# Scale and shift of a normed attention result: from GpSimd to fused VectorE steps, with a new order of the tail

## What was changed

The scale and shift, four GpSimd operations on each half of a group (subtract the mean, times gamma, times the root, plus beta), become two VectorE steps for each sequence: (o - mean) * gamma, and (that) * root + beta. The four semaphores between the two engines go, with VectorE's wait on `tail_read` before it overwrites `o_tok`. Stage "cm" moves from the end of its slot to right behind the scores. The nine pieces of the tail get new slots, and in phase 3 new places, as do the next group's norm ("ln") and the square of relu ("kact").

```diff
-RANK = {"xt": -1, "tail": 2, "affine": 10, "ss": 1, "mt": 1.1, ..., "bo": 0, "cm": 9}
-TAIL = (14, 14, 15, 18, 18, 18, 19, 19, 20)
-AFFINE, OUTPUT = (14, 14, 15, 15, 16, 16, 17, 17), 21
+RANK = {"xt": -1, "tail": 2, "affine": 2, "cm": 1.05, "ss": 1, "mt": 1.1, ..., "bo": 0}
+TAIL = [(14, ("tail", 0)), (14, ("tail", 1)), (14, ("affine", 0, 0)), (15, ("affine", 0, 1)), (15, ("tail", 2)),
+        (15, ("affine", 1, 0)), (16, ("affine", 1, 1)), (16, ("tail", 3)), (17, ("tail", 4)), (17, ("tail", 5)),
+        (18, ("tail", 6)), (19, ("tail", 7)), (20, ("tail", 8))]
+OUTPUT = 21
...
-        affine = [("affine", k, half, 0) for k in range(4) for half in range(2)]
+        first, second = ([("affine", k, half, 0) for half in range(2)] for k in range(2))
+        inner = turned(3) + [("r", 0), ("r", 1), ("diff",), ("kact",)]
         if part == "first":
-            return (tail[0:2] + [("k", 0), ("k", 1)] + turned(3) + tail[2:3] + [("diff",)] + affine
-                    + [("r", 0), ("r", 1), ("kact",), ("mix",)] + ln + [("vv", 0), ("vv", 1)])
+            return (tail[0:2] + first + [("k", 0), ("k", 1)] + inner + tail[2:3] + second + [("mix",), ("vv", 0), ("vv", 1)]
+                    + tail[3:5] + ln[0:2] + tail[5:7] + ln[2:3])
         if part == "second":
-            return ([("k", 0), ("k", 1)] + turned(3) + [("diff",)] + tail[3:9] + [("r", 0), ("r", 1), ("kact",), ("mix",)]
-                    + [("vv", 0), ("vv", 1), ("oqt", 0), ("woq", 0, 0), ("woq", 1, 0)] + ln)
+            return ([("k", 0), ("k", 1)] + inner + tail[7:8] + [("mix",)] + tail[8:9] + [("vv", 0), ("vv", 1)]
+                    + [("oqt", 0), ("woq", 0, 0), ("woq", 1, 0)] + ln)
...
-                    elif stage == "affine":          # GpSimd
-                        if k == 0:
-                            pool.wait_ge(tail_mean, st.tailed(n) + 1)
-                            pool.tensor_tensor(o2, o_tok[:, two], mvt[:, two, 0:1].to_broadcast(shape), ALU.subtract
-                                               ).then_inc(tail_read, 1)
...
-                        if ph == 2 and st.part in ("loop", "third", "last") and b == 0:
-                            dve.wait_ge(tail_read, 2 * i)
...
+                    elif stage == "affine":          # VectorE
+                        k, half, n = at
+                        dve.drain()
+                        if (k, half) == (0, 0):
+                            dve.wait_ge(w_in["rows"], 16 * 4)
+                        for b in (2 * half, 2 * half + 1):
+                            if k == 0:
+                                stt(o_norm[:, b, :], o_tok[:, b, :], mvt[:, b, 0:1], rows[:, 0], ALU.subtract, ALU.mult)
+                            else:
+                                stt(o_norm[:, b, :], o_norm[:, b, :], rstdt[:, b:b + 1], rows[:, 1], ALU.mult, ALU.add)
...
-                            dve.drain().then_inc(tail_rstd, 1)
+                            dve.drain()
                         elif k == 3:
-                            dve.wait_ge(tail_affine, 2 * (st.tailed(n) + 1))
                             mean_square(qst, o_norm)
```

More of the change, by code:

```diff
@@ L98, in gate @@
     return [("gate", k) for k in range(GATES.get(phase, 0))]
-RANK = {"xt": -1, "tail": 2, "affine": 10, "ss": 1, "mt": 1.1, "kv": 1.2, "q": 1.3, "qk": 1.3, "vp": 1.5, "kt": 1.4, "av": 1.6,
-        "to": 1.7, "xa": 1.8, "ts": 1.8, "ot": 1.8, "wo": 1.9, "oqt": 0.5, "woq": 1.95, "bo": 0, "cm": 9}
-TAIL = (14, 14, 15, 18, 18, 18, 19, 19, 20)
-AFFINE, OUTPUT = (14, 14, 15, 15, 16, 16, 17, 17), 21
+RANK = {"xt": -1, "tail": 2, "affine": 2, "cm": 1.05, "ss": 1, "mt": 1.1, "kv": 1.2, "q": 1.3, "qk": 1.3, "vp": 1.5, "kt": 1.4, "av": 1.6,
+        "to": 1.7, "xa": 1.8, "ts": 1.8, "ot": 1.8, "wo": 1.9, "oqt": 0.5, "woq": 1.95, "bo": 0}
+TAIL = [(14, ("tail", 0)), (14, ("tail", 1)), (14, ("affine", 0, 0)), (15, ("affine", 0, 1)), (15, ("tail", 2)),
+        (15, ("affine", 1, 0)), (16, ("affine", 1, 1)), (16, ("tail", 3)), (17, ("tail", 4)), (17, ("tail", 5)),
+        (18, ("tail", 6)), (19, ("tail", 7)), (20, ("tail", 8))]
+OUTPUT = 21
 def attention(phase, part, following):
@@ L135, in attention @@
     if phase == 2:
[L136 to L139, removed]
+        for slot, stage in TAIL:
+            at(slot, *stage)
         at(OUTPUT, "oqt")
@@ L708, in flamingo_kernel @@
         shift_ready, xn_made = sem("shift_ready"), sem("xn_made")
-        tail_mean, tail_read = sem("tail_mean"), sem("tail_read")
-        tail_rstd, tail_affine = sem("tail_rstd"), sem("tail_affine")
         side_ready, side_read = sem("side_ready"), sem("side_read")
@@ L1032, in _ @@
                         pool_quantise(st, at)
-                    elif stage == "affine":
[L1035 to L1038, removed]
-                        if k == 0:
-                            pool.wait_ge(tail_mean, st.tailed(n) + 1)
-                            pool.tensor_tensor(o2, o_tok[:, two], mvt[:, two, 0:1].to_broadcast(shape), ALU.subtract
-                                               ).then_inc(tail_read, 1)
[L1043 to L1052, removed]
                     elif stage == "bo":
@@ L2137, in _ @@
                             for b in range(GB):
-                                ins = dve.bn_aggr(mvt[:, b, :], st6t[:, b, :])
-                            ins.then_inc(tail_mean, 1)
+                                dve.bn_aggr(mvt[:, b, :], st6t[:, b, :])
                         elif k == 1:
```

## What the kernel has to compute

```python
# second attention: q, k, v from bit_linear, 16 query heads, 8 key heads
scores = jnp.einsum('bhgnd,bhsd->bhgns', q, k)
attn = jax.nn.softmax(scores, axis=-1)
out = jnp.einsum('bhgns,bhsd->bhgnd', attn, v)          # then back to (B, N, D)
mu = jnp.mean(out, axis=-1, keepdims=True)
var = jnp.mean(jnp.square(out - mu), axis=-1, keepdims=True)
out = (out - mu) * jax.lax.rsqrt(var + LN_EPS) * ln_gamma + ln_beta
return bit_linear(out, wo)      # RMS norm, 8-bit rounding by the row's maximum, product
# feed-forward of the same layer, xr and xk being mixes of x and x of the token before
r = sigmoid(xr @ W_r.T); k = xk @ W_k.T
out = r * (square(relu(k)) @ W_v.T)
```

## Baseline

| what | value |
|---|---|
| time, median of 3 runs (lowest to highest) | 1440.15 us (1439.43 to 1445.2) |
| the profiled execution's own time | 1437.41 us |
| its span | 1435.7 us |
| PE busy | 1274.0 us (89%) |
| DVE busy | 881.0 us (61%) |
| ACT busy | 572.6 us (40%) |
| POOL busy | 465.8 us (32%) |
| 777 to 819 us, inside the second attention | PE 30.57, DVE 27.97, ACT 19.55, POOL 15.28 us busy of 42 |
| 850 to 870 us, start of the block behind it | PE 16.63, DVE 10.55, ACT 5.67, POOL 8.52 us busy of 20 |

### One profiled run, no edit

How to read it: one execution, slowest core, us unless ns; L and a number is a source line. 1 busy time by engine, 2 the same in 40 slices (tenths; PEclk the granted TensorE clock), 3 DMA queues, 4 the chain that set the end, 5 groups by cost and what they waited for, 6 DMA issues and landing times.

```text
span 1435.7 us, 28839 instructions
## 1 busy us (share of the span) xinstructions
PE 1274.0 (89%) x11554; PEld 1078.9 (75%) x11554; DVE 881.0 (61%) x2092; ACT 572.6 (40%) x1063; POOL 465.8 (32%) x539
## 2 busy tenths in 40 slices
PE   5999999998899999997876755899979799988997
PEld 4888888877788888886655634578868677767997
DVE  6877675765675555564666677656655455535773
ACT  4444443444433323324654411245531455542331
POOL 5534344336523332334354234111100221111232
PEclk9999999999999999997887858999998999997998
DMA  6010000023112121215000000000000000000000
GB/s 228 1 60 1 16 1 1 1 95 134 60 46 74 45 75 45 74 45 184 2 2 1 2 1 0 1 16 17 16 16 1 1 17 17 16 2 1 16 16 30
DMA packets 21797, 49.49 MB, mean 34 GB/s; under 512 B 4824, under 2 KB 11744, under 8 KB 20896
## 3 DMA queue, kind: packets, MB, share of 16 engines
q1 hardware_dynamic: 21664, 47.64, 9.7%
HBM read 45.40 MB, written 2.23 MB: 33 GB/s over the span
## 4 chain that ended last, share of the span: by engine, by line
PE 65%; DVE 12%; issue 9%; ACT 5%; POOL 3%; POOLq 2%; DVEq 2%; DMA 1%; SPq 0%; ACTq 0%
PE d_bank L1080 14%; PE a_bank L1080 9%; PE s_pair L1080 8%; PE t_pair L1263 4%; PE t_pair L1080 4%; PE a_bank L1309 3%; PE s_pair L1255 3%; PE s_pair L1393 3%; PE t_pair L1393 3%; DVE xn L1868 2%; PE t_pair L1340 2%; PE s_pair L1340 1%; PE d_bank L1219 1%; PE a_bank L1294 1%; POOLq L1038 1%
## 5 line engine op out<-in xcount | busy, mean ns | idle before, releaser
L1957 DVE TENSOR_REDUCE cmxs<-s_pair 128x8 f32<-128x1024 f32 x96 | 117.0, 1219 | 72.9 <-PE s_pair L1255 72.0
L1263 PE MATMUL t_pair<-work_q,work_k 32*128 32x128 f32 x1536 | 149.8, 313 | 0.0
L1255 PE MATMUL s_pair<-work_k,work_q 32*128 32x256 f32 x768 | 115.7, 421 | 27.9 <-DVE cmxs L1957 10.6
L1263 PEld LDWEIGHTS t_pair<-work_q,work_k 32*128 32x128 f32 x1536 | 125.8, 201 | 2.0
L953 POOL TENSOR_TENSOR work_k_r<-work_k,work_k_r 128x512 fp32r<-128x512 f32 x56 | 72.2, 1290 | 157.0 <-ACT work_k_r L1670 157.0
L1255 PEld LDWEIGHTS s_pair<-work_k,work_q 32*128 32x128 f32 x768 | 75.5, 200 | 43.1 <-DVE cmxs L1957 21.5
L1670 ACT ACTIVATE work_k_r<-work_k 128x512 fp32r<-128x512 f32 x56 | 35.4, 632 | 144.3 <-DVE work_k L2072 135.6
L991 POOL TENSOR_TENSOR head_out_r<-head_out,w_ffn_r 128x512 fp32r<-128x512 f32 x32 | 41.3, 1292 | 151.7 <-ACT head_out L1614 151.7
L1260 PE MATMUL t_pair<-c_hi 12*128 12x128 bf16 x768 | 88.4, 226 | 2.3 <-ACT c_hi L1593 2.1
L933 POOL TENSOR_TENSOR rstds<-nv,minus_half 128x4 f32<-128x4 f32 x31 | 33.8, 1090 | 163.1 <-DVE nv L1856 163.0
L1016 POOL TENSOR_TENSOR c_hi<-cmxs,ones 128x16 bf16<-128x16 f32 x48 | 10.8, 225 | 219.7 <-DVE cmxs L1957 219.7
(11 more groups left out here) (597 smaller groups left out, 4110.8 us busy)
## 6 DMA issues: line engine op xcount, KB each, us to landing
x_hi<-coef_rows SPq DMA_DIRECT2D x16, 512.0 KB, 3.6
c_hi<-coef_rows SPq DMA_DIRECT2D x16, 512.0 KB, 3.6
ctxT<-in_ctxT SPq DMA_DIRECT2D x10, 512.0 KB, 3.5
w_ffn<-in_w SPq DMA_DIRECT2D x3, 1024.0 KB, 6.8
w_ffn<-in_w SPq DMA_DIRECT2D x1, 2304.0 KB, 8.8
work_v<-in_ctx SPq DMA_DIRECT2D x4, 512.0 KB, 3.9
w_ffn<-in_we SPq DMA_DIRECT2D x1, 2048.0 KB
out<-x SPq DMA_DIRECT2D x4, 512.0 KB, 3.0
```

The costliest lines, as they stand in the source:

```text
L1255: mm_s = pe.matmul(s_pair[:, e, f * 256:(f + 1) * 256].rearrange("p (e k) -> p e k", e=2), qT[strip(r), f, seq], kTm[strip(r), f, :, seq], ...
L1263: mm_t = pe.matmul(t_pair[:, e, m * P:(m + 1) * P], kTm[strip(r), f, m % 2, seq_t], qT[strip(r), f, seq_t], start=False, stop=True)
L1957: dve.tensor_reduce(cmxs[:, j // 2 % 2, 2 * (j % 2):2 * (j % 2) + 2, :], s_pair[:, :, :].rearrange("p e (m k) -> p e m k", m=4), AX.X, ALU.max
```

## On the chip

The edit saved 0.98% of the run time.

The changed kernel takes 1427.92 us (median of 6 runs, 1425.14 to 1430.91), beside 1441.35 us for the kernel before in the same comparison (6 runs, 1439.43 to 1445.2). The ratio is 0.9902, with a 95% interval of 0.9883 to 0.9921: faster by 1%. The forecast was 1432 us, range 1424 to 1440.

What follows compares the result with a forecast made beforehand. It took no engine as full: the chain of short hand-overs between tensor, vector and GpSimd sets the time. 2 us from the second attention's boundaries plus 6 us from the recurrent block: 1440 - 8 = 1432 us, range 1424 to 1440.

Steps and rivals of the forecast that it cites:

- VectorE's wait for GpSimd goes, and the added steps take back about as much: Second attention's group boundaries: the 2.54 us wait goes; pairs landing there and in the next slot lose about as much.
- 1 us in each of two boundaries and nothing in the third: Second attention: 1 us won at each of two group boundaries, nothing at the third, where VectorE is already the limit.
- Finer pieces relieve the later slots: Second attention, later slots of a group: finer tail pieces separate mean square and maximum; counted in the 1 us per boundary.
- About 6 us in the recurrent block: Recurrent block after the second attention: slow-down of about 4 us plus wait, 6.5 us together, of which about 6 stay.
- VectorE's wait of 2.47 us for the root of the next norm: Recurrent block: GpSimd's eight long operations delay this root; the 2.47 us wait counts within the 6.5 us.
- The earlier place of the split of the maxima moves nothing: Second attention: moving the split earlier gains 0, as the GpSimd work it passes disappears anyway.
- The rival, the added VectorE steps on the path (1445 us): All four group tails: 3.8 us added on the path, next norm later, 1445 us; chance 0.09 for slower by over 0.5%.

## Review

### Why the prediction was right, and where its sum was off

The prediction said 1432 us, 8 us won, with 0.55 for faster by over 0.5%. The kernel took 1427.92 us, 13.4 us less by the medians, 11.0 us less between two marks that enclose the change in the traces. Direction and range were right; terms of the sum were mis-sized in both directions. The marks are the first root of the tail, which is the norm behind the second attention, and the first reduction of maxima of the third attention.

**The main cause.** GpSimd's tensor_tensor operations on 128x512 held VectorE up while both ran. VectorE's total busy time stayed (881.0 us before, 880.4 after), although 32 new steps of 14.9 us in all were put on it; so about 15.5 us of holding had gone. With the eight GpSimd operations per group put back on a buffer that nobody reads, the kernel took 1447.56 us and VectorE 900.9 us. With the same places in GpSimd's queue filled by fills of about the same length, which read nothing, it took 1431.01 us and VectorE 880.9 us. So the 16.5 us between the two are the price of holding VectorE up, and not of GpSimd's queue. By the marks 13.5 of 17.0 us of it lie behind the third group boundary and in the recurrent block. This price was measured in the new program, where VectorE has eight more steps per group that can be held. For the old program the 15.5 us of busy time are the nearest number, and how much of them lay on the path was not measured by itself.

The trace agrees here with the Trainium skill, "SBUF — State Buffer", section "Who interferes with whom": a VectorE instruction with two SBUF inputs contends with a GpSimd instruction that reads SBUF, not with one that only writes it. The steps of 128x256 with two tensor inputs took 902 ns on average in the kernel with reads and 482 ns in the one with fills. That does not cover the steps of 128x4 with one tensor input, which form the recurrent block's mix of each token with the one before, and they were the largest single hold in the kernel before. Eight of them took 1.00 to 1.23 us each beside reading operations, 8.9 us in all, and take 0.23 us with GpSimd free. Beside fills, which only write, four of eight still took 0.35 to 0.65 us. The same section of the Trainium skill also says that VectorE's 2-port modes contend with GpSimd as such. The held one-input steps fit that, but no trace here shows the mode in which they ran, and a fill is also a shorter instruction (0.52 us) than a reading operation (1.05 to 1.30 us). Which of the two spares them is open.

**"VectorE's wait for GpSimd goes, and the added steps take back about as much": right for the boundary slot.** From the root to the second reduction of maxima behind it, the first boundary took 736.48 - 728.20 = 8.28 us before and 739.58 - 730.18 = 9.40 us after, 1.1 us longer, and the second 1.2 us longer. What the wait was worth was bounded by taking it away alone, with a second buffer. The kernel took 1438.13 us, ratio 0.9991 with an interval of 0.9974 to 1.0007, so at most 3.7 us for all three boundaries. At the second boundary VectorE then waited 1.36 us for TensorE in place of 2.54 us for GpSimd, its refinement of the root ran free, and its next norm ran into the same GpSimd operations (4.04 us for 1.86).

**"1 us in each of two boundaries and nothing in the third": this term was too small.** The attention gave 2.80, 0.85 and 2.22 us, 5.9 in all where 2 were counted. The prediction counted the slow-down of VectorE beside GpSimd in the recurrent block alone. It acts in the attention too: the two held steps of the refinement, of 128x8, took 1.22 and 1.08 us there and take 0.17 each now. At the first two boundaries the cause of the gain is not settled. The run with the second buffer gained 3.59 and 1.54 us there in its trace with all of GpSimd's work in place, so the wait and the refinement's hold together can account for it. Behind the third boundary that run gained nothing (0.02 us). There VectorE is the limit, and the prediction therefore counted nothing, but the mix of the next block had four 128x4 steps of 1.01, 1.00, 1.23 and 1.22 us. The holds that ended were more than the 3.9 us of new steps put on VectorE: it was busy 27.50 us before and 26.43 after, and the stretch fell from 34.32 to 32.10 us. With reading operations put back on GpSimd it took 38.37 us, with fills 31.81.

**"Finer pieces relieve the later slots": not shown, and not needed.** With the work moved to VectorE and every stage left in its old slot and the block in its old order, the kernel took 1428.2 us, the same as the full change, and 196.23 us between the marks beside 197.77. Putting the old order back in the block alone left the block at 76.81 us, where the change had 76.80; the median of that kernel was 1431.04 us, 3.1 above the full change, with intervals that just overlap.

**"About 6 us in the recurrent block": nearly right.** It gave 5.1 us. The four 128x4 steps fell from 1.00, 1.23, 1.22 and 1.00 us to 0.23 each, 3.5 us in all. TensorE's wait for the mix fell from 3.84 to 1.69 us. The other part of the term, VectorE's wait of 2.47 us for the root of the next norm, was not on the path in the way that was said. That root begins 20.95 us behind the last group's root in the changed kernel (20.55 before) and 14.90 us behind it with the old order of the block, and the block takes 76.8 us in both. The same shape free of GpSimd was read off another instruction (0.17 us); the mix's own step takes 0.23 us.

**"The earlier place of the split of the maxima moves nothing": right, with a wrong reason.** In the kernel before it passes none of the scale and shift operations of its own slot, for those stood behind it already (rank 10, against 9). In the changed kernel it passes the second root of the tail. With the split put back at the end of its slot the transposition came 0.4 us later in the first group and 2.4 us later in the second. The kernel took 1430.89 us, 3.0 above the full change with overlapping intervals, and 196.80 us between the marks, so the traces show no loss.

**The rival, the added VectorE steps on the path (1445 us), did not come.** The steps are about as large as said (481 and 536 ns on average against 474 estimated), but the time that they needed was about what GpSimd's holding had taken from VectorE (14.9 against 15.5 us).

The 2.4 us between the 13.4 us of the medians and the 11.0 us of the two traces are not explained. One profiled run of each kernel is compared, their whole spans differ by only 7.2 us, and runs of one kernel lie up to 9 us apart.

### What to carry to other kernels

Work moved to an idle GpSimd isn't free for VectorE: look for VectorE instructions that take a multiple of their time when a GpSimd operation stands beside them in the timeline (all two-input steps that were held here stood beside one that reads SBUF), and add the excess to the price of the GpSimd operation. Four GpSimd passes that fuse to two short VectorE steps came back here at no cost in VectorE's busy time. Where a wait on a busy neighbour is removed, check what the engine meets next: with the wait alone gone, the hold moved from the refinement to the norm.

### What the runs showed of the hardware that was not expected

- A VectorE step of 128x4 took 1.67 us beside a GpSimd operation of 1.94 us, and a tenth of that (0.16 us) without. The smallest steps lose most for their size, up to the rest of the GpSimd operation.
- Four fused steps beside a row of GpSimd operations took 5.26 us in place of 1.84 us, and VectorE's busy time grew by 20.5 us from 32 GpSimd operations of 37.6 us in all, on whose results nothing depended.
- Not every VectorE instruction is held: the reduction of maxima (128x8 from 128x1024) took 1216 ns on average in the kernel with the reading operations, where seven of them overlapped one, and 1219 ns in the changed kernel.
- GpSimd's operations take longer too: two of its operations of 128x512 took 3.44 us beside the mix (from 866.61 us in the kernel before) and 2.67 us beside the refinement (from 783.80 us).
- Fills of 128x512 (524 ns each, 64 of them) at the same places cost 3 us by the medians (1431.01 against 1427.92), within the two kernels' intervals, and nothing between the marks (197.79 and 197.77 us).
